# A graph layer with gathers: moving the group sums within each step, and cutting weights through PSUM

**Profile.** The page is one execution under the profiler, slowest core; times in us unless marked ns, Lnnn a source line. Parts: engine busy times, 40 slices in busy tenths (PEclk is TensorE's granted clock), DMA queues, the critical chain, the costliest instruction groups (busy, mean ns, idle before and its releaser), DMA issues.

```text
span 1027.0 us, 13772 instructions
## 1 busy us (share of the span) xinstructions
PE 916.8 (89%) x4807; PEld 589.5 (57%) x4807; DVE 440.8 (43%) x903; ACT 192.5 (19%) x327; POOL 745.8 (73%) x789
## 2 busy tenths in 40 slices
PE   3488988989899998989989898988989898898997
PEld 1145755655566565656656465655656565564666
DVE  5343434434444443444444354434434444443543
ACT  2221211211111121112112121211212121121121
POOL 6777777777777777777777777777777777777740
PEclk9589999999989999999999999999999999999999
DMA  8868777877777787777778778777877777777740
GB/s 299 300 194 246 236 232 227 248 235 231 245 231 234 233 248 231 231 238 242 231 231 248 232 230 243 238 229 229 248 235 229 242 238 232 229 244 238 230 142 19
DMA packets 80844, 236.68 MB, mean 230 GB/s; under 512 B 14792, under 2 KB 16590, under 8 KB 80824
## 3 DMA queue, kind: packets, MB, share of 16 engines
q0 software_dynamic: 62560, 205.05, 67.5%
q1 hardware_dynamic: 17844, 31.30, 8.4%
q10 hardware_dynamic: 420, 0.11, 0.1%
HBM read 223.59 MB, written 12.80 MB: 230 GB/s over the span
## 4 chain that ended last, share of the span: by engine, by line
POOL 54%; PE 21%; issue 18%; DMA 4%; DVE 1%; ACT 1%; ACTq 0%; POOLq 0%
POOL raw L359 54%; PE hp L1029 7%; PE y L1046 6%; PE acc L980 4%; DMA raw<-in_x_dram,idx_all 4%; PE acc L992 2%; PE turned L1015 1%; DVE rstT_lo L629 1%; PE turned L1005 1%; ACT rstT_hi L442 1%; PE y L1171 0%; PE hp L1171 0%; DMA idx_first<-in_src_dram 0%; POOL raw L365 0%; DVE rst L623 0%
## 5 line engine op out<-in xcount | busy, mean ns | idle before, releaser
L359 POOL DMA_INDIRECT raw<-in_x_dram,idx_all x780 | 743.0, 953 | 240.1 <-issue 231.5
L980 PE MATMUL acc<-raw,onehot 128*32 128x512 f32 x1564 | 201.5, 627 | 80.1 <-DMA raw<-in_x_dram,idx_all 77.3
L1029 PE MATMUL hp<-w_hi,rstT_hi 128*128 128x512 f32 (+1 forms) x392 | 164.7, 420 | 9.3 <-DVE rstT_lo L629 7.8
L1029 PE MATMUL hp<-w_hi,rstT_lo 128*128 128x512 f32 (+1 forms) x392 | 165.1, 421 | 0.0
L1029 PE MATMUL hp<-w_lo,rstT_hi 128*128 128x512 f32 (+1 forms) x392 | 157.9, 403 | 0.0
L1046 PE MATMUL y<-w_hi,hT_hi 128*128 128x512 f32 x384 | 156.8, 408 | 0.0
L980 PEld LDWEIGHTS acc<-raw,onehot 128*32 128x32 f32 x1564 | 40.3, 111 | 201.0 <-DMA raw<-in_x_dram,idx_all 118.2
L1046 PE MATMUL y<-w_hi,hT_lo 128*128 128x512 f32 x384 | 154.6, 403 | 0.0
L1046 PE MATMUL y<-w_lo,hT_hi 128*128 128x512 f32 x384 | 154.0, 401 | 0.0
L612 DVE TENSOR_TENSOR sums_lo<-acc,sums_hi 128x512 fp32r<-128x512 f32 x66 | 45.7, 692 | 247.1 <-ACT sums_hi L435 247.0
L652 DVE SCALAR_TENSOR_TENSOR hT_lo<-turned,hT_hi 128x512 fp32r<-128x512 f32 (+1 forms) x98 | 67.6, 690 | 147.3 <-ACT hT_hi L449 147.3
(11 more groups left out here) (107 smaller groups left out, 620.7 us busy)
## 6 DMA issues: line engine op xcount, KB each, us to landing
raw<-in_x_dram,idx_all POOLq DMA_INDIRECT x780, 3.8
xt<-in_x_dram SPq DMA_DIRECT2D x48, 256.0 KB
out_dram<-z SPq DMA_DIRECT2D x48, 256.0 KB, 3.8
stage<-in_L_gnn_W_dram SPq DMA_DIRECT2D x6, 512.0 KB, 10.9
hb<-in_L_gnn_W_dram SPq DMA_DIRECT2D x1, 512.0 KB, 5.6
z<-in_L_gnn_W_dram SPq DMA_DIRECT2D x1, 512.0 KB, 6.6
b1b<-in_L_gnn_b_dram SPq DMA_DIRECT2D x1, 512.0 KB, 10.3
stage<-in_dst_dram SPq DMA_DIRECT2D x1, 387.0 KB
```

Of the source, the lines that this page charges most:

```text
L359: pool.indirect_dma_start(out=raw[:, at, b, :], out_offset=None, in_=table[:, :], in_offset=bass.IndirectOffsetOnAxis(ap=idx_all[:, s:s + ...
L980: mm = pe.matmul(acc[b * QN:(b + 1) * QN, :], onehot[:, i, k, :], raw[:, at, b, :], start=(j == 0), stop=(j == max(n for n in range(DEEP) ...
L1029: mm = pe.matmul(hp[h][0:n, :], rstT[b][:, c, 0:n], w1[a][:, c, h * D:(h + 1) * D], start=(c == 0 and a + b == 0), stop=(c == TC - 1 and a ...
```

**Timings so far.**

- median of 3 runs: 1027.56 us (1027.02 to 1030.08)
- profiled execution: 1029.02 us, span 1027.0 us
- mean granted TensorE clock: 0.97
- TensorE matmul (PE) busy: 916.8 us, 89%
- GpSimd (POOL) busy: 745.8 us, 73%
- VectorE (DVE) busy: 440.8 us, 43%
- ScalarE (ACT) busy: 192.5 us, 19%
- POOL idle before gathers, "issue": 231.5 us, 760 times, at most 0.3
- POOL idle before gathers, for PE: 8.6 us, 20 times, at most 2.8
- PE idle for gathered data: 77.3 us, 45 times, at most 5.0

**Reference program.**

```python
# x (6250, 512), src and dst (100000,) with dst sorted, W1 (512, 1024), W2 (1024, 512)
msgs = x[src]
neigh = segment_sum(msgs, dst, num_segments=6250)
rst = (1.0 + eps[0]) * x + neigh
h = maximum(rst @ W1 + b1, 0.0)
h = h @ W2 + b2
out = layernorm(x + (h + x), axis=-1)      # over 512, eps 1e-5
```

**Change tried.** In every step TensorE's `quads` move to other places between the products, and ScalarE's and VectorE's `sums_hi` and `sums_lo` move with them. Steps 0, 1 and 2 of a round took 1, 2 and 1 groups; they now take 1, 1 and 2. The last round, which had its own order, uses the same steps. For the weights, ScalarE, besides writing the high part, copies each half of a piece into PSUM (`hp` for pieces 0 to 3, `y` for 4 to 7), and VectorE subtracts from that copy instead of from the SBUF stage.

```diff
@@ weights
+        def cut_room(q, h):
+            return hp[h][:, :] if q < TC else y[:, :]
+        def halves_before(q, h):
+            if q < TC:
+                return 2 * (q - 1) + h + 1 if q > 0 else 0
+            return 2 * q + h
 # ScalarE
                 act.activation(weights(q)[0], wstage[q], ACT.Copy).then_inc(s_whi, 1)
+                if q == 0:
+                    act.wait_ge(s_idx, 3)
+                for h in range(2):
+                    free = halves_before(q, h)
+                    if free:
+                        act.wait_ge(s_wlo, free)
+                    act.activation(cut_room(q, h), wstage[q][:, h * D:(h + 1) * D], ACT.Copy).then_inc(s_wcopy, 1)
 # VectorE
-                dve.tensor_tensor(lo, wstage[q], hi.bitcast(F32), ALU.subtract).then_inc(s_wlo, 1)
+                for h in range(2):
+                    cols = slice(h * D, (h + 1) * D)
+                    dve.wait_ge(s_wcopy, 2 * q + h + 1)
+                    dve.tensor_tensor(lo[:, cols], cut_room(q, h), hi[:, cols].bitcast(F32),
+                                      ALU.subtract).then_inc(s_wlo, 1)
@@ TensorE
             def step_0(m, T):
-                take(one, 12)
-                quads(4 * m + 1, 1, 1, 2 * m)
-                take(one, 4)
+                take(one, 16)
                 hidden_T(T, 0)
                 take(one, 8)
-                take(two, 6)
+                take(two, 4)
                 hidden_T(T, 1)
+                take(two, 2)
+                quads(4 * m + 1, 1, 1, 2 * m)
                 take(two, 6)
                 level2(T + 1, 0, groups_of(m, 0))
...
             def step_1(m, T):
-                take(one, 4)
-                quads(4 * m + 2, 2, 0, 2 * m + 1)
-                take(one, 12)
+                take(one, 16)
                 hidden_T(T, 0)
                 take(one, 8)
-                take(two, 6)
+                quads(4 * m + 2, 2, 0, 2 * m + 1)
                 hidden_T(T, 1)
-                take(two, 6)
+                take(two, 8)
                 level2(T + 1, 1, groups_of(m, 1))
-                take(two, 2)
-                quads(4 * m + 3, 3, 1, 2 * m + 1)
+                take(two, 8)
                 rst_T(T + 1)
-                take(two, 10)
+                take(two, 8)
             def step_2(m, T):
                 take(one, 16)
                 hidden_T(T, 0)
+                quads(4 * m + 3, 3, 1, 2 * m + 1)
                 take(one, 8)
                 take(two, 4)
                 hidden_T(T, 1)
-                take(two, 4)
-                quads(4 * m + 4, 0, 0, 2 * m + 2)
+                take(two, 6)
+                if type(m) is int and m == ROUNDS:
+                    quads(PART, 0, 0, PART // 2)
+                else:
+                    quads(4 * m + 4, 0, 0, 2 * m + 2)
                 take(two, 6)
                 level2(T + 1, 2, groups_of(m, 2))
-                take(two, 5)
+                take(two, 4)
                 rst_T(T + 1)
-                take(two, 5)
+                take(two, 4)
@@ TensorE, last round: steps 1 and 2 of their own, with quads 4 products into the step, go
+            step_1(m, 3 * m)
+            step_2(m, 3 * m + 1)
             T = 3 * m + 2
             take(one, 16)
             hidden_T(T, 0)
             take(one, 8)
-            take(two, 2)
             quads(PART + 1, 1, 1, PART // 2)
             hidden_T(T, 1)
-            take(two, 6)
+            take(two, 8)
             level2(T + 1, 0, groups_of(m + 1, 0))
```

More of the change, by code:

```diff
@@ L207, in build @@
         s_wlo = sem("s_wlo")
+        s_wcopy = sem("s_wcopy")
         s_onehot = sem("s_onehot")
@@ L461, in normalise, with norm @@
                                scale=rstd[:, f:f + 1]).then_inc(s_norm, 1)
+            def norm(T, f):
+                if not (type(T) is int and T < 0):
+                    root(T, f)
+                    normalise(T, f)
             def step_0(m, T):
-                root(T - 1, 1)
-                normalise(T - 1, 1)
-                sums_hi(4 * m + 1, 1, 3 * m - 1)
+                norm(T - 1, 1)
                 h_hi(T, 0)
                 h_hi(T, 1)
+                sums_hi(4 * m + 1, 1, 3 * m - 1)
                 rst_hi(T + 1)
             def step_1(m, T):
-                if not (type(T) is int and T == 0):
-                    root(T - 1, 2)
+                norm(T - 1, 2)
+                h_hi(T, 0)
                 sums_hi(4 * m + 2, 2, None if type(m) is int and m == 0 else 3 * m)
-                if not (type(T) is int and T == 0):
-                    normalise(T - 1, 2)
-                h_hi(T, 0)
                 h_hi(T, 1)
-                sums_hi(4 * m + 3, 3, None if type(m) is int and m == 0 else 3 * m + 1)
                 rst_hi(T + 1)
             def step_2(m, T):
-                root(T - 1, 0)
-                normalise(T - 1, 0)
+                norm(T - 1, 0)
                 h_hi(T, 0)
+                sums_hi(4 * m + 3, 3, None if type(m) is int and m == 0 else 3 * m + 1)
                 h_hi(T, 1)
@@ L521, in _ @@
             m = ROUNDS
[L522 to L540, removed]
+            step_0(m, 3 * m - 1)
+            step_1(m, 3 * m)
+            step_2(m, 3 * m + 1)
             T = 3 * m + 2
-            root(T - 1, 1)
-            normalise(T - 1, 1)
+            norm(T - 1, 1)
             h_hi(T, 0)
@@ L599, in one_hots @@
             def one_hots(t, i):
-                one_hot(t, i, GSLOTS * t, GSLOTS)
+                if type(t) is int and t == PART:
+                    one_hot(t, i, GSLOTS * t, DEEP)
+                elif type(t) is int and t > PART:
+                    one_hot(t, i, GSLOTS * PART + DEEP, SLOTS - GSLOTS * PART - DEEP)
+                else:
+                    one_hot(t, i, GSLOTS * t, GSLOTS)
             def select(T, f, groups):
@@ L682, in step_0 @@
                 scale_shift(T - 1, 1)
-                sums_lo(4 * m + 1, 1)
                 h_lo(T, 0)
@@ L689, in step_0 @@
                 one_hots(4 * m + 3, 3)
+                sums_lo(4 * m + 1, 1)
                 make_rst(T + 1, 0, m)
@@ L698, in step_1 @@
                     take_moments(T - 1, 2)
-                sums_lo(4 * m + 2, 2)
+                add_bias(T, 0)
                 if not first:
                     scale_shift(T - 1, 2)
-                add_bias(T, 0)
                 h_lo(T, 0)
                 add_bias(T, 1)
+                sums_lo(4 * m + 2, 2)
                 h_lo(T, 1)
@@ L708, in step_1 @@
                 make_rst(T + 1, 1, m)
-                sums_lo(4 * m + 3, 3)
                 rst_lo(T + 1)
@@ L718, in step_2 @@
                 h_lo(T, 0)
+                sums_lo(4 * m + 3, 3)
                 add_bias(T, 1)
@@ L1022, in layer1 @@
                 if first:
-                    pe.wait_ge(s_wlo, TC)
+                    pe.wait_ge(s_wlo, 2 * TC)
                 for h in range(HALVES):
@@ L1038, in layer2 @@
                 if first:
-                    pe.wait_ge(s_wlo, WPIECES)
+                    pe.wait_ge(s_wlo, 2 * WPIECES)
                 else:
```

**Forecast.** The prediction took GpSimd's gather chain, or the tail behind it, to bound the kernel. A start loss of 9.7 us less an end gain of 7.0 gave +2.7 us: 1030.0 us, range 1024.5 to 1034.5.

**Effect.** New time over old: 0.9959, so close to no change.

The change makes the kernel a little faster: 1023.15 us, median of 6 runs (1022.66 to 1024.05), against 1026.94 us for the kernel before (6 runs, 1026.36 to 1030.08). The ratio is 0.9959, with a 95% interval of 0.9947 to 0.997. The forecast was 1030.0 us, slower, with a range from 1024.5. Of the profiled executions, before took 1029.02 us (span 1027.0) and after 1023.08 us (span 1021.0), a difference of 6.0 us in the spans; about 2 us of it belong to the one profiled execution of before, which is above its own median.

The account below looks back on a forecast made before the run.

Parts of the forecast that it names:

- the gathers set the pace: Whole kernel: 780 GpSimd gathers, one every 1.25 us, set the pace; TensorE waits for their data in most rounds.
- the copies free them: Start: low parts taken from SBUF alone stretch four gathers; ending this lets GpSimd's chain run 4.7 us sooner.
- in the middle waits only move: Middle rounds: TensorE has some 5 us of wait in a round, so the new order only moves waits.
- which gather waits for group 2: Start: the gather at 54.78 us, taken as group 4's first, needs group 2's first quad; chain 9.7 us later.
- the late release: First step: weight cuts of 3.0 us each end near 59; some 5.5 us more work releases group 4 at 64.5.
- the end: Last steps: TensorE's last wait moves to group 60; last group at 991.9 instead of 999.4, net gain 7.0 us.
- The strongest way to a faster end: Start: weight cuts finish sooner, TensorE's clock already up, group 4 released near 60, about 1024 us; faster given 0.17.

**Why the prediction was wrong.**

**The main cause of the gain.** Copying the weights into PSUM ends the stretching of gathers. Before, VectorE's subtractions with both inputs in SBUF held up four gathers, which took 2.71, 1.90, 1.96 and 1.97 us instead of 0.95; with the copies they take 0.95. With the copies alone in the old kernel, the first gather of group 4 (the 49th), which the pacing chain must pass, starts 5.2 us sooner (64.55 for 69.79). In the whole change it starts only 2.9 us sooner (66.89), because it waits 2.35 us more than the usual 0.30 for the sums of group 2; from there to the end, in TensorE's new order, it takes 3.1 us less (954.1 for 957.2). Together these are the 6.0 us between the two spans. In the old kernel the copies alone measured 0.9955 of its time where the whole change measured 0.9954 on the same chip. The new order has a gain of its own (alone it measured 0.9966, on another chip). Neither half alone has the wait: it comes of group 2's later place behind slow copies, and it eats up about what the order gives. With that wait taken away by a second PSUM bank for the copies, the kernel measured 0.9933.

That it is the operand in PSUM, and not that the copies also make two subtractions of 512 columns with pauses out of one of 1024, was not tried by itself. The trace of the kernel before speaks for the operand: its 49 additions of 512 columns with one input in PSUM (`xt<-xt,b2p`) held up no gather, as every gather beside them took at most 0.95 us but one, which a subtraction from SBUF stretched. The gather at 13 us that was long in both kernels (1.61 us, then 1.19) ran beside a subtraction with both inputs in SBUF that the change left as it was.

**Right: the gathers set the pace, and the copies free them.** The forecast said that stretched gathers cost 4.7 us and that these go. They do: after the change from 14 us on no gather takes over 1.05 us. The Trainium skill, page "SBUF — State Buffer", section "Who interferes with whom", says that a VectorE instruction with two SBUF inputs contends with a GpSimd instruction that reads SBUF. The traces agree: a gather reads its row numbers (`idx_all`) from SBUF, and the four gathers took 1.90 to 2.71 us beside subtractions from SBUF and 0.95 beside those from PSUM. The forecast also said that in the middle waits only move, and the pace there stayed: the mean interval between gathers was 1250.2 ns before and 1250.8 after.

**Wrong, and decisive for the direction: which gather waits for group 2.** The forecast took the gather that started at 54.78 us for the first of group 4 and so priced the late sums of group 2 at 9.7 us of delay. The profile named TensorE as what released it, but its idle time was the 0.30 us that stand before every gather. Counting gathers, twelve to a group, makes it the 37th, the first of group 3; the first of group 4 is the 49th, at 69.79. So there were 15 us of slack that the forecast did not see, and the chain came out 2.9 us earlier (66.89), not 9.7 us later.

**Right in kind, too small: the late release.** The forecast said that the slow cuts through one PSUM bank (3.0 us a piece) delay a bias addition, that TensorE waits for it at the low clock, and that group 4's gathers are released at 64.5. The cuts ended at 59.9 (59 in the forecast), and the gather went at 66.89, 2.4 us later than forecast: 7.0 us passed between the two, not 5.5. A second bank for the copies brought group 2 from 65.06 to 61.18, removed the wait and 2.1 us of the time, which shows both the mechanism and its price. But with the right gather a release at 64.5 would have been no wait at all, since the copies alone let it start at 64.55.

**Right in kind, too large: the end.** The forecast said that TensorE's last wait for data moves from group 61 to group 60 and the end gains 7.0 us on the same gather times. The last wait did move (943.12 to 925.07), but from the 49th gather to the end the profiled kernels took 957.2 us before and 954.1 after, 3.1 less (3.5 less from the 757th gather on). The forecast put the last group at 991.9 on the old gather times; it came at 992.98 with gathers 2.5 earlier, so 995.5 on the old ones, 3.6 late. Of that, 1.9 us are the rest of the step behind the wait: it took 7.6 us (926.1 to 933.74) and not 5.7; the clock had fallen (granted clock 0.79 from 926 to 934 us), and the first products took 0.63 us instead of 0.39. Another 1.9 us are the three steps behind it: 52.9 us (933.74 to 986.67) and not 51.0, all at granted clock 1.00. Most of that is the third, which also sums the short group 64: 19.1 us and not 17.6, when the like step of the kernel before had taken 18.8 (973.74 to 992.53). The other two differences cancel to about 0.2: the data landed 0.5 us sooner, the last step took 0.3 longer to the group.

**What the sum would have been.** With the right gather and the forecast's own figures otherwise, there is no wait, and the sum is -4.7 - 7.0 = -11.7 us, or 1015.9 us: about as far off, on the other side. Only with the measured wait of 2.35 us and the measured end of 3.1 us does it come to -4.7 + 2.4 - 3.1 = -5.4 us, against 6.0 us between the two spans and 3.8 us between the medians. About 0.5 us more came at the start, most of it in the gather at 13 us (1.61 us before, 1.19 after).

**The strongest way to a faster end was another than the one named.** The forecast tied it to weight cuts that end sooner and a TensorE clock already up. Neither came (the cuts ended at 59.9 and the products behind them ran at a granted clock of 0.50), and the time was still on that side.

**What to carry to other kernels.**

Before a wait is priced, count which instruction it belongs to: in a long row of equal transfers the ring's depth says which one waits, and a releaser beside the usual idle time is no wait. Where GpSimd issues transfers at the pace that bounds a kernel, give VectorE's two-input instructions one operand from PSUM, but look at what the copies delay: here a second PSUM bank was worth half as much again as the change. Two halves of a change that gain 0.35% each need not add up. Here a wait that neither half has alone stood between them: with it the two together measured 0.9954 to 0.9959, and without it 0.9933, where the product of the two ratios is 0.9928.

**What the runs showed that was not expected.**

A fall of TensorE's clock behind its last wait went with an end about 2 us later, in the same kernel. The copies alone were profiled twice, with the gathers level within 0.1 us. In the execution with span 1019.7 the products behind the last wait ran at the high level, granted clock 1.00 from 933 to 943 us:

```profile
937.50 1.07 PE L1000 MATMUL acc<-raw,onehot 128*32 128x512 f32 x8 [2.84 <-DMA raw<-in_x_dram,idx_all]
938.49 0.50 PE L1049 MATMUL hp<-w_hi,rstT_hi 128*128 128x512 f32 x1
938.83 0.39 PE L1049 MATMUL hp<-w_hi,rstT_lo 128*128 128x512 f32 x1
```

In the one with span 1021.8 the wait was 0.26 us longer and ended 0.42 us later, the clock fell (0.83 in the same stretch), and the next step began 2.0 us later (951.82 for 949.84), so some 1.6 us fall to the lower clock:

```profile
937.92 1.93 PE L1000 MATMUL acc<-raw,onehot 128*32 128x512 f32 x8 [3.10 <-DMA raw<-in_x_dram,idx_all]
939.78 0.80 PE L1049 MATMUL hp<-w_hi,rstT_hi 128*128 128x512 f32 x1
940.38 0.63 PE L1049 MATMUL hp<-w_hi,rstT_lo 128*128 128x512 f32 x1
```

The profiled execution of before had such a fall too, which may be why it lay 2.1 us above its median. In the five profiled executions with the new order the clock fell there each time, with waits of 3.2 to 3.8 us; whether it always does was not tried.

The gathers' own interval differs between executions: 1250.2 to 1253.5 ns as a mean over 678 of them. 3.3 ns over some 700 gathers are 2.3 us, as much as the wait that was looked for, so single spans of this kernel are compared by the starts of the same gathers, not by their ends.
